# Two of four units turned by squares, exponentials one step earlier, and a new order on VectorE, in a two-layer attention kernel

## Chip, cores and metric

The kernel runs on the 8 cores of one Trainium2 chip. Each core works on 8 of the 64 batch elements, and the cores exchange nothing. The metric is the device time of the slowest core in microseconds (us). An engine is called by its profile name: PE (TensorE), DVE (VectorE), ACT (ScalarE), POOL (GpSimd), SP (the queue that issues the DMAs).

## What is computed

Two transformer layers over x (64 x 128 rows x 128), each with self attention, cross attention over a context of 77 rows of 96, and a gated feed-forward part. Everything is float32.

```
x = cross_attention(layer_norm(x, g1, b1), layer_norm(x, g1, b1), Wq1, Wk1, Wv1, Wo1, bo1) + x
x = cross_attention(layer_norm(x, g2, b2), context, Wq2, Wk2, Wv2, Wo2, bo2) + x
h, gate = split(layer_norm(x, g3, b3) @ Wff1 + bff1)
x = h * gelu(gate) @ Wff2 + bff2 + x
# in an attention: 16 heads of 64, softmax(q k^T / 8) v, then @ Wo + bo
```

## The kernel before

The attention of one batch element (16 heads) is cut into four **units** of four heads, q = 0 to 3. A layer has 32 units of self attention and 32 of cross attention, and each unit has its **step** S. Steps 0 to 63 of a layer are the units, steps 64 to 72 are mostly feed-forward, and step 73 is step 0 of the next layer. Each engine has its own instruction queue, written out by hand as a loop over the steps; within a queue the order is fixed, and engines meet through semaphores.

What happens to unit k of step S, before:

- step S, PE: `make_scores`, three matmuls into one of two score banks `sc_ps` (line 684). It needs the exponentials of unit k-2 to be done with the bank (line 673).
- step S, DVE: `nmax`, the negated row maximum over the bank (line 977), the first thing that DVE does in a step.
- step S+1 (`EXP_LAG` 1), ACT: four exponentials with row sums (line 835), the first thing that ACT does in a step. DVE then takes the reciprocals of the sums (line 1001), and POOL normalises `probs` (line 547).
- step S+3 (`T_LAG`): `probs` is turned. For q = 1 to 3 PE transposes four 128x128 blocks into `tr_ps` (line 695) and ACT copies them to `pt` (line 846). For q = 0 (`BY_SQUARES` 1) DVE turns 32x32 squares into `sq` (line 955), and SP stores `sq` to DRAM (line 435) and, once the values of the batch before are weighed, fetches the squares in their new places into `pt_sq` with one DMA for each column of squares (4 in self, 3 in cross attention, line 441).
- at q = 3, step S+4 (`PV_LAG`): PE `weigh_values`, 32 matmuls (line 716), which wait for every `pt` and `pt_sq` of the batch. ACT copies the first half of the result to `ot` and DVE the second (line 394).
- step S+5: PE `project` (line 728). DVE adds the result to x and takes row statistics (lines 928, 933). In cross attention, but for the last batch element, the second half of the projection and the addition come at step S+6.

**Items** are the other work, placed on steps by the tables of `Plan`: the folded key weights `w` (ACT rounds `w_hi`, line 809, DVE takes the rest `w_lo`, line 886), the products `p` of the weights (`a_hi`, `a_lo`), the values `v` (DVE copies them, line 895), and the rows `x` (turned by PE, then `xt_hi` on ACT and `xt_lo` on DVE). In each step one item is "first", before the turning, the others are the "rest", behind turning, weighing and projection; rows come last. Items share three PSUM banks. ACT's queue in a step is: exponentials of S-1, first item, copy of the turned block, first half of `ot`, late rows and the rest. DVE's is: maximum, first item, reciprocals, squares, second half of `ot`, the rest, addition to x with statistics, normalised rows.

In the lean half of cross attention (steps 48 to 63) there are no `w` items, since the second group of four batch elements has its weights by then.

Of the kernel before, what the change touches and what calls it, by code (L numbers as in the profile page):

```python
# [5 lines left out]
F32 = mybir.dt.float32  # L6
# [6 lines left out]
P = 128  # L13
# [3 lines left out]
HG = 4  # L17
UPB = HEADS // HG
BY_SQUARES = 1
BY_PE = UPB - BY_SQUARES  # L20
LAYERS = 2
# [9 lines left out]
EXP_LAG, T_LAG, PV_LAG, Y_LAG = 1, 3, 4, 5  # L31
# [17 lines left out]
CROSS_W_AT = ([-7] + 4 * [-6] + [-4] + 3 * [-3] + 3 * [-2] + 2 * [-1] + 2 * [1],  # L49
              [2, 3, 4, 4, 5, 5, 6, 7, 8, 8, 9, 9, 10, 11, 12, 13])  # L50
# [23 lines left out]
class Plan:  # L74
# [13 lines left out]
    def __init__(self):  # L88
# [10 lines left out]
        for L in range(LAYERS):  # L99
# [12 lines left out]
            for g in range(1, SELF.groups):  # L112
# [15 lines left out]
            self.rows(cross + 6, L, 1, 1)  # L128
# [9 lines left out]
            for n in range(2):  # L138
                for b in range(B):
                    for half in range(2):  # L140
                        late = 1 if n else half if b % 2 else 0
                        self.put(base + n * UNITS + b * UPB + 1 + late, ("v", L, n, b, half))
# [82 lines left out]
def block_kernel(nc, x_in, ctx_in, wqk, wv, wo, bo, par, w1, w2, turns, out):  # L225
# [20 lines left out]
    with ctx:  # L246
# [39 lines left out]
        sq = sb("sq", [P, SQUARES, BY_SQUARES * HG, SQUARE])  # L286
        pt_sq = sb("pt_sq", [P, SQUARES, BY_SQUARES * HG, SQUARE])
# [43 lines left out]
        turned, pt_s, squares_turned, stored, moved = sem("turned"), sem("pt_s"), sem("squares_turned"), sem("stored"), sem("moved")  # L331
# [26 lines left out]
        def wait_probs_free(engine, k):  # L358

            if k % UPB < BY_SQUARES:  # L360
                engine.wait_ge(squares_turned, k // UPB * BY_SQUARES + k % UPB + 1)
            else:
                engine.wait_ge(turned, turned_by_pe(k))

# [33 lines left out]
        def _(sp):  # L398
# [3 lines left out]

            def load_wv(L, n):
# [24 lines left out]
            def move_squares(L, n, b):  # L428

                ab = att_batch(L, n, b)  # L430
                sp.wait_ge(squares_turned, (ab + 1) * BY_SQUARES)
                squares = PHASES[n].squares
                if ab:
                    sp.wait_ge(moved, moved_by(ab - 1))
                sp.dma_start(turns[:, 0:squares], sq[:, 0:squares].rearrange("p j h c -> p j (h c)")).then_inc(stored, 16)
                sp.wait_ge(stored, 16 * (ab + 1))
                if ab:
                    sp.wait_ge(pv, 2 * ab)
                for j in range(squares):
                    rows = min(SQUARE, (PHASES[n].J - j * SQUARE + 15) // 16 * 16)  # L440
                    sp.dma_start(pt_sq[j * SQUARE:j * SQUARE + rows].rearrange("c i h x -> c i (h x)"),
                                 turns[:, j].rearrange("(i c) x -> c i x", i=SQUARES)[0:rows]).then_inc(moved, 16)

            for S in STEPS:
                L, T = divmod(S, PERIOD)
                if L < LAYERS and S >= 0:
                    if T == 0:
                        sp.wait_ge(item_made, done("p", L, 0, 1, 1))
                        load_raw(L, 1, 0)
                        load_raw(L, 1, 1)  # L450
                    if T == 2:
# [4 lines left out]
                    if T == 3 and L:  # L456
                        sp.wait_ge(y_half, 2 * att_batch(L, 0, 0))
                        load_wo(L, 1)
                    if T == 28:
                        sp.wait_ge(item_made, done("p", L, 1, 1, 1))  # L460
                        sp.dma_start(raw_f, w1[L]).then_inc(f1_in, 16)
                    if T == 28 and L + 1 < LAYERS:
                        splits_done(("wv", L, 1, 1))
                        load_wv(L + 1, 0)
                    if T == UNITS + 12 and L + 1 < LAYERS:
                        sp.wait_ge(y_half, 2 * att_batch(L, 1, 0))
                        load_wo(L + 1, 0)
                    if T == UNITS + 19 and L + 1 < LAYERS:
                        splits_done(("f1", L, 0, 1))
                        load_raw(L + 1, 0, 0)  # L470
# [622 lines left out]
```

## Time and profile before

| | us |
|---|---|
| median of three runs (lowest, highest) | 435.31 (435.17, 435.97) |
| profiled execution, its own time | 434.61 |
| its span on the slowest core | 432.8 |
| spans of the other cores | 431.4 to 432.8 |
| PE, ACT, DVE, POOL busy | 420.8, 333.0, 313.7, 171.1 |

The profiled execution took 434.61 us, 0.7 below the median of the runs, and its span is 1.8 shorter than it. The granted clock of TensorE is 1.00 on every core but one (0.999), which is its upper level of 2.4 GHz. A busy share says how long an engine had an instruction, not who waited for it.

### The profile page before, as it was taken

The page shows a single profiled execution, that of the slowest core. Times are in us where ns is not written, and L with a number is a line of the kernel's source. Part 1 is how long each engine was busy: PE and PEld are TensorE (multiplying, and loading weights), DVE is VectorE, ACT ScalarE, POOL GpSimd, SP SyncE. Part 2 cuts the span into 40 slices and gives each one's busy share as a digit, 9 for nine tenths or more (in the row PEclk, how much of TensorE's full clock was granted, in tenths as well). Part 3 has the DMA queues.
Part 4 walks back from the last instruction along what each step waited for, and adds up shares of the span by engine and source line. Part 5 has one row for each costly group of instructions (what it writes and reads, how often), then busy time and mean ns, then how long its engine had stood idle before and what let it go on. Part 6 is the DMA issues. An engine that isn't in the chain of part 4 may idle for free.

```text
span 432.8 us, 10613 instructions; the slowest of 8 cores (431.4 to 432.8 us)
## 1 busy us (share of the span) xinstructions
PE 420.8 (97%) x3574; PEld 377.8 (87%) x3574; DVE 313.7 (72%) x780; ACT 333.0 (77%) x1343; POOL 171.1 (40%) x220
## 2 busy tenths in 40 slices
PE   7989999999999999999999999999999999999997
PEld 7878888888997998888988889898899898898897
DVE  2978777797767866865779876869776777676554
ACT  2787887888887888886367978788898788889722
POOL 2546553424232754531222546434433332635220
PEclk9999999999999999999999999999999999999999
DMA  7932011110410134110022111110131111111101
GB/s 194 243 116 63 32 27 48 50 52 29 142 46 17 41 95 144 39 53 17 0 86 87 48 51 51 48 48 28 27 97 51 35 35 37 35 52 50 35 3 48
DMA packets 24374, 25.98 MB, mean 60 GB/s; under 512 B 3648, under 2 KB 19520, under 8 KB 24320
## 3 DMA queue, kind: packets, MB, share of 16 engines
q1 hardware_dynamic: 24320, 25.30, 19.7%
q8 instruction: 29, 0.48, 0.5%
q14 instruction: 25, 0.20, 0.2%
HBM read 17.42 MB, written 7.86 MB: 58 GB/s over the span
## 4 chain that ended last, share of the span: by engine, by line
PE 86%; DVE 5%; DMA 3%; ACT 3%; issue 1%; SPq 1%; POOL 1%; DVEq 0%
PE ot_ps L716 14%; PE ot_ps L728 13%; PE it_ps L560 9%; PE tr_ps L695 9%; PE it_ps L562 8%; PE it_ps L561 8%; PE sc_ps L560 7%; PE sc_ps L561 6%; PE sc_ps L562 6%; PE tr_ps L743 2%; DMA x<-in_x 2%; PE ot_ps L743 2%; PE it_ps L618 1%; ACT probs L835 1%; PE it_ps L580 1%
## 5 line engine op out<-in xcount | busy, mean ns | idle before, releaser
L547 POOL TENSOR_TENSOR probs<-probs,rrec 128x308 f32<-128x308 f32 (+1 forms) x128 | 111.5, 871 | 193.6 <-DVE rrec L1001 193.3
L835 ACT ACTIVATE probs<-sc_ps,nmax 128x128 f32<-128x128 f32 (+1 forms) x512 | 170.8, 355 | 2.5 <-DVE nmax L977 2.1
L835 ACT ACTIVATION_READ_ACCUMULATOR probs<-sc_ps,nmax 128x1 f32 x512 | 109.4, 214 | 0.0
L886 DVE TENSOR_TENSOR w_lo<-it_ps,w_hi 128x312 fp32r<-128x312 f32 (+1 forms) x128 | 73.7, 583 | 34.0 <-ACT w_hi L809 32.6
L809 ACT CAST w_hi<-it_ps 128x312 fp32r<-128x312 f32 (+1 forms) x128 | 64.8, 510 | 29.4 <-PE it_ps L562 26.4
L977 DVE TENSOR_REDUCE nmax<-sc_ps 128x4 f32<-128x308 f32 (+1 forms) x128 | 73.3, 573 | 10.2 <-PE sc_ps L562 9.5
L846 ACT COPY pt<-tr_ps 128x512 f32<-128x512 f32 (+1 forms) x96 | 56.9, 593 | 18.3 <-PE tr_ps L695 17.3
L728 PE MATMUL ot_ps<-wo_sb,ot 128*128 128x128 f32 x512 | 64.7, 275 | 0.0
L728 PEld LDWEIGHTS ot_ps<-wo_sb,ot 128*128 128x128 f32 x512 | 60.8, 192 | 0.0
L695 PE MATMUL tr_ps<-ident,probs 128*128 128x128 f32 (+1 forms) x384 | 57.7, 272 | 0.0
L560 PE MATMUL sc_ps<-w_hi,xt_hi 128*128 128x312 f32 (+1 forms) x128 | 51.5, 402 | 2.3 <-ACT probs L835 2.3
L695 PEld LDWEIGHTS tr_ps<-ident,probs 128*128 128x128 f32 (+1 forms) x384 | 47.7, 143 | 4.9
L716 PE MATMUL ot_ps<-pt,v_sb 128*64 128x128 f32 (+1 forms) x768 | 47.4, 273 | 0.0
L895 DVE COPY v_sb<-it_ps 128x512 f32<-128x512 f32 (+1 forms) x64 | 42.7, 677 | 4.7 <-PE it_ps L562 3.3
L561 PE MATMUL sc_ps<-w_lo,xt_hi 128*128 128x312 f32 (+1 forms) x128 | 45.0, 351 | 0.0
L562 PE MATMUL sc_ps<-w_hi,xt_lo 128*128 128x312 f32 (+1 forms) x128 | 44.8, 350 | 0.0
L716 PEld LDWEIGHTS ot_ps<-pt,v_sb 128*64 128x64 f32 (+1 forms) x768 | 43.1, 137 | 0.0
L560 PE MATMUL it_ps<-xt_hi,a_hi 128*128 128x256 f32 x128 | 38.0, 297 | 2.1 <-DVE xt_lo L919 1.4
L562 PE MATMUL it_ps<-xt_hi,a_lo 128*128 128x256 f32 x128 | 36.1, 282 | 0.0
L561 PE MATMUL it_ps<-xt_lo,a_hi 128*128 128x256 f32 x128 | 36.0, 282 | 0.0
L560 PEld LDWEIGHTS sc_ps<-w_hi,xt_hi 128*128 128x128 f32 x128 | 24.1, 189 | 9.7 <-ACT probs L835 3.7
L394 ACT COPY ot<-ot_ps 128x512 f32<-128x512 f32 x32 | 18.7, 585 | 14.7 <-PE ot_ps L716 14.7
(100 smaller groups left out, 772.7 us busy)
## 6 DMA issues: line engine op xcount, KB each, us to landing
pt_sq<-turns SPq DMA_DIRECT2D x96, 64.0 KB, 2.0
turns<-sq SPq DMA_DIRECT2D x16, 256.0 KB, 2.0
turns<-sq SPq DMA_DIRECT2D x16, 192.0 KB, 1.9
raw<-in_wqk SPq DMA_DIRECT2D x4, 512.0 KB, 5.8
wo_sb<-in_wo SPq DMA_DIRECT2D x4, 512.0 KB, 8.0
raw<-in_wqk SPq DMA_DIRECT2D x4, 448.0 KB, 8.8
hid<-in_wv SPq DMA_DIRECT2D x2, 512.0 KB, 6.8
raw<-in_w SPq DMA_DIRECT2D x2, 512.0 KB, 4.6
```

Of the source, the lines that this page charges most:

```text
L547: nc.gpsimd.tensor_tensor(pr, pr, rrec[:, k % PRING, :].unsqueeze(2).to_broadcast([P, HG, J]), ALU.mult).then_inc(probs_normed, 1)
L560: nc.tensor.matmul(out_, l_hi, r_hi, start=True, stop=False)
L561: nc.tensor.matmul(out_, l_hi, r_lo, start=False, stop=False)
L562: return nc.tensor.matmul(out_, l_lo, r_hi, start=False, stop=True)
L695: ins = nc.tensor.transpose(tr_ps[0:J, t * P:(t + 1) * P], probs[:, k % PRING, t, 0:J], ident[:])
L716: ins = nc.tensor.matmul(ot_ps[half][DH * (h % 2):DH * (h % 2) + DH, col:col + P], v_sb[0:J, ab % VRING, h * DH:(h + 1) * DH], turned_h, s ...
L728: ins = nc.tensor.matmul(y_ps[:, 0:P], ot[:, half, ch, :], wo_sb[:, n, c, :], start=(c == 0), stop=(c == CHUNKS - 1))
L809: nc.scalar.copy(w_hi[:, w_slot(g), cols], src[:, 0:ph.HI * ph.GJ]).then_inc(item_hi_s, 1)
L835: ins = nc.scalar.activation(probs[:, k % PRING, t, 0:ph.J], sc_ps[k % 2][:, t * ph.JP:t * ph.JP + ph.J], ACT.Exp, bias=nmax[:, k % PRING, ...
L846: nc.scalar.copy(pt[0:J, q - BY_SQUARES, :], tr_ps[0:J, :]).then_inc(pt_s, 1)
L886: nc.vector.tensor_tensor(w_lo[:, w_slot(g), cols], src[:, 0:ph.HI * ph.GJ], w_hi[:, w_slot(g), cols].bitcast(F32), ALU.subtract).then_inc ...
L977: nc.vector.tensor_reduce(nmax[:, k % PRING, :], sc_ps[k % 2][:, 0:HG * ph.JP].rearrange("p (h j) -> p h j", h=HG)[:, :, 0:ph.J], AX.X, AL ...
```

## The change

`BY_SQUARES` is 2: units q = 0 and q = 1 are both turned by squares, each with its own half of `pt_sq`, its own place in DRAM and its own semaphores, and `sq` is a ring of two. PE turns q = 2 and q = 3 only. The squares come at step S+2 (`SQUARES_LAG`) on DVE and SP; SP stores q = 0 at one step, and at the next stores q = 1 and fetches both. ACT takes the exponentials of unit k in its own step S, behind the late rows of the step before and the first item, ahead of the copy of the turned block. DVE begins a step with squares, then the reciprocals of the unit before, then the maximum. Values of cross attention are made at the first and third step of a batch element and not both at the third; weight items, rows and weight loads have new steps, and four of the loads are issued in halves on two steps. Weighing waits for the values and the squares of each half by itself.

```diff
-BY_SQUARES = 1
+BY_SQUARES = 2
+SQ_RING = 2
-EXP_LAG, T_LAG, PV_LAG, Y_LAG = 1, 3, 4, 5
+RECIP_LAG, SQUARES_LAG, T_LAG, PV_LAG, Y_LAG = 1, 2, 3, 4, 5
...
-                for s, count in enumerate((0, 0, 3, 1, 0, 1, 2, 1)):
+                for s, count in enumerate(SELF_W_AT[g]):     # {1: (0,0,2,1,1,2,1,1), 2: (0,0,3,1,1,1,1,1), 3: (0,0,3,1,1,2,0,1)}
...
# SP
+            def fetch_squares(L, n, b, q, k):
+                squares, j_rows = PHASES[n].squares, PHASES[n].J
+                sp.wait_ge(stored[q], 16 * (k // UPB + 1))
+                if k >= UPB:
+                    sp.wait_ge(pv, 2 * att_batch(L, n, b))
+                for j in range(squares):
+                    rows = min(SQUARE, (j_rows - j * SQUARE + 15) // 16 * 16)
+                    sp.dma_start(pt_sq[j * SQUARE:j * SQUARE + rows, q],
+                                 turns[q, :, j].rearrange("(i c) x -> c i x", i=SQUARES)[0:rows]).then_inc(moved[q], 16)
...
-                unit = unit_at(S - T_LAG)
-                if unit and unit[3] == BY_SQUARES - 1:
-                    move_squares(*unit[:3])
+                unit = unit_at(S - SQUARES_LAG)
+                if unit and unit[3] < BY_SQUARES:
+                    L, n, b, q, k = unit
+                    store_squares(*unit)
+                    if q:
+                        fetch_squares(L, n, b, q - 1, k - 1)
+                    if q == BY_SQUARES - 1:
+                        fetch_squares(*unit)
...
# ACT
-                unit = unit_at(S - EXP_LAG)
+                for it in plan.late.get(S - 1, []) + plan.first.get(S, []):
+                    item_hi(it)
+                unit = unit_at(S)
                 if unit:
                     exponentials(*unit)
-                for it in plan.first.get(S, ()):
-                    item_hi(it)
...
# DVE
+                unit = unit_at(S - SQUARES_LAG)
+                if unit and unit[3] < BY_SQUARES:
+                    turn_squares(*unit)
+                unit = unit_at(S - RECIP_LAG)
+                if unit:
+                    k = unit[4]
+                    dve.wait_ge(exps, k + 1)
+                    nc.vector.reciprocal(rrec[:, k % PRING, :], rsum[:, k % PRING, :]).then_inc(recips, 1)
                 unit = unit_at(S)
```

**DVE in the lean half of cross attention.** In layer 0, from the copy of `ot` that follows the weighing through most of one batch element. `nmax` is the maximum of the step, `rrec` the reciprocals, `v_sb` the values. Before:

```order
L394 COPY ot<-ot_ps 128x512 [waits y_half,pv]
L977 TENSOR_REDUCE nmax<-sc_ps 128x4 [waits scores]
L1001 RECIPROCAL rrec<-rsum 128x4 [waits exps]
L977 TENSOR_REDUCE nmax<-sc_ps 128x4 [waits scores]
L1001 RECIPROCAL rrec<-rsum 128x4 [waits exps]
L928 TENSOR_TENSOR x<-x,ot_ps 128x128 [waits x_biased,y_half]
L933 BN_STATS stats<-x 128x6 [waits resid]
L977 TENSOR_REDUCE nmax<-sc_ps 128x4 [waits scores]
L895 COPY v_sb<-it_ps 77x512 [waits pv,item_made]
L1001 RECIPROCAL rrec<-rsum 128x4 [waits exps]
```

After, from the same copy:

```order
L400 COPY ot<-ot_ps 128x512 [waits y_half,pv]
L1011 RECIPROCAL rrec<-rsum 128x4 [waits exps]
L1017 TENSOR_REDUCE nmax<-sc_ps 128x4 [waits scores]
L926 COPY v_sb<-it_ps 77x512 [waits pv,item_made]
L1011 RECIPROCAL rrec<-rsum 128x4 [waits exps]
L1017 TENSOR_REDUCE nmax<-sc_ps 128x4 [waits scores]
L959 TENSOR_TENSOR x<-x,ot_ps 128x128 [waits x_biased,y_half]
L964 BN_STATS stats<-x 128x6 [waits resid]
L987 STREAM_TRANSPOSE sq<-probs 128x4x3x32 [waits stored0,probs_normed]
L1011 RECIPROCAL rrec<-rsum 128x4 [waits exps]
L1017 TENSOR_REDUCE nmax<-sc_ps 128x4 [waits scores]
```

Reciprocals, which wait for the exponentials of the unit before, now stand ahead of the maximum and not behind it, and the squares stand ahead of both.

**ACT at the same place.** The rows from one copy of `ot` to the second copy of a turned block. Before:

```order
L394 COPY ot<-ot_ps 128x512 [waits y_half,pv]
L835 ACTIVATE probs,rsum<-sc_ps,nmax 128x77 [waits turned,nmax_s]
L835 ACTIVATE probs,rsum<-sc_ps,nmax 128x77 x3
L846 COPY pt<-tr_ps 77x512 [waits pv,turned]
L835 ACTIVATE probs,rsum<-sc_ps,nmax 128x77 [waits squares_turned,nmax_s]
```

After:

```order
L400 COPY ot<-ot_ps 128x512 [waits y_half,pv]
L867 ACTIVATE probs,rsum<-sc_ps,nmax 128x77 [waits squares_turned,nmax_s]
L867 ACTIVATE probs,rsum<-sc_ps,nmax 128x77 x3
L867 ACTIVATE probs,rsum<-sc_ps,nmax 128x77 [waits squares_turned,nmax_s]
L867 ACTIVATE probs,rsum<-sc_ps,nmax 128x77 x3
L878 COPY pt<-tr_ps 77x512 [waits pv,turned]
```

One copy of a turned block per batch element is gone, and the exponentials behind the copy of `ot` are those of the step that follows the weighing, not those of the step of the weighing.

**ACT in a step of self attention with three `w` items**, after; PE has just made the scores of this step:

```order
L867 ACTIVATE probs,rsum<-sc_ps,nmax 128x128 [waits turned,nmax_s]
L867 ACTIVATE probs,rsum<-sc_ps,nmax 128x128 x3
L878 COPY pt<-tr_ps 128x512 [waits pv,turned]
L841 CAST w_hi<-it_ps 128x512 [waits item_made] x3
L867 ACTIVATE probs,rsum<-sc_ps,nmax 128x128 [waits turned,nmax_s]
```

And DVE in the same step:

```order
L1017 TENSOR_REDUCE nmax<-sc_ps 128x4 [waits scores]
L917 TENSOR_TENSOR w_lo<-it_ps,w_hi 128x512 [waits item_hi_s] x3
L987 STREAM_TRANSPOSE sq<-probs 128x4x4x32 [waits stored1,probs_normed]
L1011 RECIPROCAL rrec<-rsum 128x4 [waits exps]
L1017 TENSOR_REDUCE nmax<-sc_ps 128x4 [waits scores]
```

The first `w_hi` of a step stands ahead of its exponentials; those of the rest stand behind exponentials that wait for this step's own maximum. (The third `w_hi` of the row x3 is already the first item of the next step.)

## Rows read from the trace of the kernel before

**Rows 1.** The page: busy time of PE, and the chain that ended last, by engine.
```profile
PE 420.8 (97%) x3574; PEld 377.8 (87%) x3574; DVE 313.7 (72%) x780; ACT 333.0 (77%) x1343; POOL 171.1 (40%) x220
PE 86%; DVE 5%; DMA 3%; ACT 3%; issue 1%; SPq 1%; POOL 1%; DVEq 0%
```
**Rows 2.** Chain in order of time (start us, us, what): exponentials, one turning, weighings of layer 0.
```profile
18.37 1.41 ACT probs L835 x8
...
36.79 1.97 PE ot_ps L716 x32
...
88.87 1.90 PE ot_ps L716 x32
...
95.41 0.44 PE tr_ps L695 x4
...
137.98 1.90 PE ot_ps L716 x32
...
158.10 1.90 PE ot_ps L716 x32
...
191.87 1.90 PE ot_ps L716 x32
...
202.85 1.90 PE ot_ps L716 x32
```
**Rows 3.** One group of instructions by form, ACT: count | busy us, mean ns | idle before.
```profile
L809 ACT CAST w_hi<-it_ps 128x512 fp32r<-128x512 f32 x64 | 37.7, 592 | 17.3 <-PE it_ps L562 14.7
```
**Rows 4.** Groups by form, DVE.
```profile
L886 DVE TENSOR_TENSOR w_lo<-it_ps,w_hi 128x512 fp32r<-128x512 f32 x64 | 43.7, 688 | 16.4 <-ACT w_hi L809 15.8
L977 DVE TENSOR_REDUCE nmax<-sc_ps 128x4 f32<-128x512 f32 x64 | 43.4, 679 | 1.4 <-PE sc_ps L562 0.8
L955 DVE STREAM_TRANSPOSE sq<-probs 128x512 f32<-128x512 f32 x16 | 10.9, 681 | 0.0
L955 DVE STREAM_TRANSPOSE sq<-probs 128x384 f32<-128x384 f32 x16 | 8.9, 554 | 0.0
```
**Rows 5.** Timeline of the lean half, layer 1 (start us, us, engine line op).
```profile
368.17 0.66 PE L716 MATMUL ot_ps<-pt_sq,v_sb 77*64 77x128 f32 x8
...
370.18 0.69 DVE L394 COPY ot<-ot_ps 128x512 f32<-128x512 f32 x1 [0.55 <-PE ot_ps L716]
...
370.80 0.48 DVE L977 TENSOR_REDUCE nmax<-sc_ps 128x4 f32<-128x308 f32 x1
...
371.72 0.33 ACT L835 ACTIVATE probs<-sc_ps,nmax 128x77 f32<-128x77 f32 x1
...
372.81 1.06 PE L728 MATMUL ot_ps<-wo_sb,ot 128*128 128x128 f32 x8
...
373.00 0.58 ACT L846 COPY pt<-tr_ps 77x512 f32<-77x512 f32 x1
373.08 0.18 DVE L1001 RECIPROCAL rrec<-rsum 128x4 f32<-128x4 f32 x1
...
373.90 0.29 DVE L928 TENSOR_TENSOR x<-x,ot_ps 128x128 f32<-128x128 f32 x1 [0.65 <-PE ot_ps L728]
...
374.14 0.39 PE L560 MATMUL it_ps<-wv_hi,c_hi 96*77 96x512 f32 x1
...
374.37 0.39 PE L561 MATMUL it_ps<-wv_lo,c_hi 96*77 96x512 f32 x1
```
**Rows 6.** Timeline, start of layer 1: maximum, and the exponentials that wait for it.
```profile
227.21 0.68 DVE L977 TENSOR_REDUCE nmax<-sc_ps 128x4 f32<-128x512 f32 x1
...
227.93 0.37 ACT L835 ACTIVATE probs<-sc_ps,nmax 128x128 f32<-128x128 f32 x1 [0.39 <-DVE nmax L977]
```
**Rows 7.** Busy time by stretch (PE, PEld, DVE, ACT, POOL), granted clock, DMA share, GB/s.
```profile
129.00:138.00 9.00, 8.03 (x57) 6.78 (x57) 6.67 (x23) 6.30 (x31) 3.29 (x5) 1.00 0.07 20
```
**Rows 8.** Waits: engine line <- engine: us in total, times, longest.
```profile
DVE w_lo L886 <- ACT w_hi L809: 32.6, 67, 2.1
...
ACT probs L835 <- DVE nmax L977: 2.1, 5, 0.6
```
**Rows 9.** The page: DMA issues, count, size and median us to landing.
```profile
pt_sq<-turns SPq DMA_DIRECT2D x96, 64.0 KB, 2.0
```

More of the change, by code:

```diff
@@ L127, in __init__ @@
             self.products(cross - 5, L, 1, 1)
-            self.rows(cross + 6, L, 1, 1)
+            self.rows(cross + 8, L, 1, 1)
             for g, steps in enumerate(CROSS_W_AT):
@@ L140, in __init__ @@
                     for half in range(2):
-                        late = 1 if n else half if b % 2 else 0
-                        self.put(base + n * UNITS + b * UPB + 1 + late, ("v", L, n, b, half))
+                        self.put(base + n * UNITS + b * UPB + (2 * half if n else 1 + half * (b % 2)), ("v", L, n, b, half))
         order = {"a": 1, "p": 2, "w": 3, "v": 4, "x": 5}
@@ L330, in block_kernel @@
         scores, nmax_s, exps, recips, probs_normed = sem("scores"), sem("nmax_s"), sem("exps"), sem("recips"), sem("probs_normed")
-        turned, pt_s, squares_turned, stored, moved = sem("turned"), sem("pt_s"), sem("squares_turned"), sem("stored"), sem("moved")
+        turned, pt_s, squares_turned = sem("turned"), sem("pt_s"), sem("squares_turned")
+        stored, moved = ([sem(f"{what}{i}") for i in range(BY_SQUARES)] for what in ("stored", "moved"))
         pv, y_half = sem("pv"), sem("y_half")
@@ L861, in _ @@
                 unit = unit_at(S - PV_LAG)
-                late = plan.late.get(S - 1, []) + plan.rest.get(S, [])
                 if unit and unit[3] == UPB - 1:
                     copy_weighed(act, nc.scalar.copy, att_batch(*unit[:3]), 0)
-                for it in late:
+                for it in plan.rest.get(S, ()):
                     item_hi(it)
@@ L949, in turn_squares @@
             def turn_squares(L, n, b, q, k):
-                ab, squares = att_batch(L, n, b), PHASES[n].squares
+                squares, m = PHASES[n].squares, squares_no(k)
                 dve.wait_ge(probs_normed, k + 1)
-                if q == 0 and ab:
-                    dve.wait_ge(stored, 16 * ab)
-                nc.vector.transpose(sq[:, 0:squares, HG * q:HG * (q + 1), :].rearrange("p j t c -> p t j c"),
+                if m >= SQ_RING:
+                    before, times = (m - SQ_RING) % BY_SQUARES, (m - SQ_RING) // BY_SQUARES + 1
+                    dve.wait_ge(stored[before], 16 * times)
+                nc.vector.transpose(sq[:, m % SQ_RING, 0:squares].rearrange("p j (t c) -> p t j c", c=SQUARE),
                                     probs[:, k % PRING, :, 0:squares * SQUARE].rearrange("p t (j c) -> p t j c", c=SQUARE)
```

104 lines of the change are left out of this document (53 added, 51 removed).

## The prediction

> **What bounds the kernel now.** I read the page's busy times first: PE is busy 420.8 of 432.8 us, and the chain that ended last is 86% PE [rows 1]. In that chain the reader should see weighing follow weighing with PE work between: in the lean half of cross attention four intervals between weighings take 191.87-158.10 = 33.8 us, 8.4 each [rows 2]. So PE is the bound, and DVE and ACT are slack. The question is whether they stay so.
>
> **What PE saves.** One group of four transposes holds PE for 0.44 us [rows 2]. One such group per batch element goes, 2 layers x 16 elements = 32 groups: 32 x 0.44 = 14.1 us. If PE stayed the bound everywhere, the profiled execution of 434.6 us would become 420.5. ACT loses 32 copies of 0.58 [rows 5]; DVE gains 32 squares of 0.68 and 0.55 [rows 4], 19.8 us on an engine with over 100 us free. All of it would be covered. The Trainium skill, VectorE: DVE Perf Modes, "Rules for kernel authors", advises TensorE for a full 128x128 transpose, since VectorE turns only 32x32 blocks. By it the move would lose; here PE's 0.44 us is on the bound and DVE's 0.68 was not, so by the row alone it would gain.
>
> **What the new order adds: a ring between ACT and DVE.** Before, DVE takes maximum k and only then waits for the exponentials of k-1, while ACT does those and has k's maximum ready when it comes to k. After, reciprocals k-1 (which wait for exponentials k-1) stand ahead of maximum k, and exponentials k wait for that maximum in the same step. The ring is exponentials -> reciprocals -> maximum -> exponentials, and no two units overlap in it. Its length in cross attention: exponentials to reciprocals 373.08-371.72 = 1.36; reciprocals to the next DVE instruction 0.10 (my estimate from the 0.18 row, whose end the next one overlaps); maximum 0.48 and 0.04 to ACT (227.93 less the end of 227.21+0.68) [rows 5, 6], with rounding 1.96 us a step. In self attention exponentials are 1.41 [rows 2], the maximum 0.68 [rows 4]: 2.3 us a step. PE's mean step would be 7.9/4 = 1.98 in the lean half and 3.1 in self attention. That looks just enough, but three things lengthen the ring.
>
> **(a) Weighing waits for the ring.** The copy of unit q=3's turned block stands on ACT behind exponentials that are now one unit later, and weighing waits for the copy. One lean batch element from the start of a weighing, t = 0: ot's second half starts at 2.01 (370.18-368.17) and DVE is free at 2.63 (370.80-370.18) [rows 5]; reciprocals 0.10, maximum 0.50, so exponentials of the first unit at 3.23; of the second at 3.23+1.96 = 5.19. For the third, DVE has more to do. Now PE starts the second half of the projection 372.81-368.17 = 4.64 after the weighing; one group of transposes (0.44) leaves this path and values, three matmuls 374.37-374.14 = 0.23 apart, enter it: 4.64-0.44+0.69 = 4.89. The addition to x follows 373.90-372.81 = 1.09 later [rows 5], at 5.98; with the statistics it takes 0.53 and the squares 0.48 (my estimates: the durations, each less the 0.07 by which DVE starts the next early), so reciprocals are at 6.99, against 6.55 by the ring, and exponentials at 7.59; then 1.28 to the copy (373.00-371.72), 0.58 of copy [rows 5] and 0.05 to PE. The next weighing starts at 9.50. Against 8.44 that is +1.1 per element, and 9.06 (+0.6) if the addition were early. Four elements a layer: +4.3.
>
> **(b) Items of the "rest" stand inside the ring.** Their w_hi comes behind the exponentials and the copy, their w_lo behind that, and DVE reaches squares, reciprocals and the next maximum only then. In self attention from exponentials to exponentials: 1.37 + copy 0.49 (it overlaps the next by 0.1) + w_hi 0.59 + 0.06 + w_lo 0.62 + values 0.62 (like ot's copy, 370.80-370.18) + squares 0.60 + reciprocals 0.10 + maximum and handover 0.72 = 5.2 us, from the durations of [rows 3 to 5], against 2.3 for a bare step. Before, the exponentials ran under this, since their maximum was ready; DVE already waits 32.6 us for w_hi [rows 8], but that lay beside PE's work.
>
> **(c) ot's first half** waits on ACT for exponentials of its own step, and PE's projection waits for it: where (b) has made them late, PE stands again.
>
> **The sum by stretch,** worked like (a), laid on the weighings of layer 0 [rows 2]:
> - First exponentials to first weighing (steps 0 to 7): now 36.79-18.27 = 18.5 (the chain shows the exponentials from 18.37 on). After, seven steps of the ring: 4.0, 5.35, 4.1 (each with rest items), 2.3, 2.3, 5.35, and 2.0 to the weighing = 25.4. +6.8.
> - Steps 8 to 23: now 88.87-36.79 = 52.1. Two pairs of elements: 25.7, where PE nearly keeps its pace (24.6 of work plus the stall of the projection), and 28.5, where the sixth step has a double item and is 5.5: 54.2. +2.1.
> - Steps 24 to 39, where 16 cross weights are made in up to three a step: now 137.98-88.87 = 49.1. The four intervals come to 18.9, 15.8, 13.7 and 14.5; the first holds a step of 6.2 (products, values and four normalised rows ahead of the next maximum), a projection that waits 3.6 for ot, and ring steps of 5.4 and 4.5. 62.9, +13.8.
> - Steps 40 to 47: now 20.1; after 12.9 and 11.3. +4.1.
> - Steps 48 to 63: +4.3 from (a). The last interval to 202.85 and the feed-forward steps, which have hardly any unit in the ring: 0 within 1 either way.
> Sum per layer +31.1; the second layer repeats the pattern, its first stretch +0.5 less. Two layers: +61.7. These sums contain PE's saving, since PE's work was counted without the 32 groups. **434.6 + 61.7 = 496 us.** The median of the runs stands 0.7 above the profiled execution, which I leave inside the rounding.
>
> **What the trace doesn't show.** The fetches double, 112 to 224, of 64 KB and less. In the lean half six issues of about 0.42 us and a landing of 2.0 [rows 9] are 4.5 us after a weighing ends, against 7.5 free until the next: nothing, and even in the old rhythm 6.5 are free. Only a landing three times as long would show. Halved loads and later ones: they are issued some steps ahead of their splits; from -1 us (a store no longer queued behind 0.5 MB of loads) to +3 (a split late once); I take 0. Exponentials in their own step free the score banks earlier; what that could give is bounded by the 12 us in which PE is idle now [rows 1], most of it at the start and the end, and it is inside the stretches worked above. PE now idles in stretches of 1 to 4 us. In the window 129 to 138 it is busy 8.03 of 9 us at a granted clock of 1.00 [rows 7], and I count no loss. The Trainium skill, TensorE: Matmul & The Clock Gate, "What's actually happening", says that throttled is the default and activity lifts it; by it, the long gaps of steps 16 to 31 could bring PE down to 1.2 GHz for a while, and the time above my sum. No row here shows the lower level.
>
> **Rivals.**
> 1. *PE stays the bound.* If ACT and DVE kept ahead, because ring and items overlap more than the fixed order tells me, the time is 420.5, with one or two us of new waits 420 to 428. It decides where the ring's step stays under PE's: for it speaks that 1.96 and 1.98 are equal and 2.3 is well under 3.1; against it that the copy for weighing now stands behind the third exponentials, which costs, even with a free ring, 0.50+0.06+1.28+0.58+0.05 = 2.5 us behind the third scores, where PE has 0.69+0.44 and one more set of scores (some 0.5, from the 1.86 left in 4.64 for two of them and half a projection) to do: 0.8 us of stall, more than the 0.44 saved. Chance 0.07.
> 2. *The ring binds only in cross attention,* and the rest items hurt half as much as I say since banks and PE run ahead: (a) 2 x 4.3, steps 40 to 47 2 x 4.1, half of the stretch 24 to 39 2 x 6.9, start 2 x 3.4, less 0.44 x 16 in self attention: 434.6+8.6+8.2+13.8+6.8-7 = 465; with the start and the self steps free, 450. Chance 0.13.
> 3. *The costs cancel.* Saving 14.1 against (a) and steps 40 to 47 alone, 16.8: within 3 us of now, and within 0.2% (0.9 us, about what a measurement of this kernel can tell from no change) only by luck. Chance 0.02.
> 4. *Ring plus a fall of the clock or late squares,* above 520. Chance 0.06.
>
> **How the numbers follow.** The forecast case, the full ring, has 0.72 and spans 475 to 520: 21 of the 61.7 us off for overlaps I missed, 24 more for stalls that feed one another. To hold 8 in 10 the range takes in the upper part of rival 2: 455 to 520. Faster 0.07 + 0.01, same 0.02, slower 0.90.
>
> **What would show it.** In the changed profile PE's busy share should fall to about 83 to 87%, and ACT's waits for nmax, 2.1 us in all now [rows 8], should be among the longest, with DVE's waits for exponentials and for w_hi. PE should wait for pt at the weighing and for ot's first half at the projection. Weighings in the lean half should be 9.5 apart, those of steps 23 to 27 about 19. The chain that ended last should lose its 86% PE to ACT and DVE. If weighings are 8 apart in the lean half, (a) is wrong; if steps 0 to 7 take 18 us again, (b) is.

## Result and profile after

| | before | after |
|---|---|---|
| median of the runs made side by side (lowest, highest), us | 435.39 (435.17, 435.97) | 514.22 (512.69, 515.08) |
| profiled execution, its own time, us | 434.61 | 514.92 |
| its span on the slowest core, us | 432.8 | 512.8 |
| spans of the other cores, us | 431.4 to 432.8 | 505.8 to 508.6 |
| mean granted clock of TensorE, by core | 0.999 to 1.000 | 0.953 to 0.966 |

The ratio after/before is 1.180, 95% interval 1.177 to 1.184: the changed kernel is slower by 79 us. The forecast was 496, in a range of 455 to 520. In one execution of experiment 8 and one of experiment 11 the cores of one die ran at a lower clock than the others, and these two are left out of the times given there.

The page of the changed kernel: busy time by engine, the granted clock in 40 slices, the chain that ended last by engine, the costliest group, and the fetches of squares. It answers to [rows 1] and [rows 9].

```profile
PE 438.8 (86%) x3446; PEld 382.7 (75%) x3446; DVE 326.1 (64%) x812; ACT 316.2 (62%) x1311; POOL 171.2 (33%) x220
...
PEclk9989999988999998798999899997999997988999
...
PE 43%; ACT 26%; DVE 21%; issue 8%; DMA 1%; SPq 0%; DVEq 0%; ACTq 0%
...
L867 ACT ACTIVATE probs<-sc_ps,nmax 128x128 f32<-128x128 f32 (+1 forms) x512 | 171.0, 350 | 91.9 <-DVE nmax L1017 89.9
...
pt_sq<-turns SPq DMA_DIRECT2D x192, 64.0 KB, 2.1
```

PE has 128 instructions fewer and yet 18 us more busy time. A lower clock is in this: one element of 74 matmuls keeps PE busy for 9.71 us at a granted clock of 0.85 (core 4) and for 8.14 us at 1.00 (core 0), rows below. ACT stood idle for 91.9 us ahead of the exponentials, nearly all of it until a maximum. In the chain PE has half of its old 86%, and ACT and DVE have the rest.

The waits of the changed kernel (engine, line, what it waited for: us in total, times, longest), in answer to [rows 8]:

```profile
ACT probs L867 <- DVE nmax L1017: 89.9, 80, 3.2
...
DVE w_lo L917 <- ACT w_hi L841: 69.5, 62, 2.0
...
PE ot_ps L748 <- ACT pt L878: 25.0, 22, 1.8
...
PE ot_ps L760 <- ACT ot L400: 16.9, 16, 1.9
DVE rrec L1011 <- ACT probs L867: 14.0, 24, 1.0
```

The wait of the exponentials rose from 2.1 to 89.9 us and that of `w_lo` from 32.6 to 69.5. Two waits of PE that were not among its waits before are the ones that lengthen the chain: weighing (L748) for the copy of a turned block, and the projection (L760) for the first half of `ot`. No wait for a DMA is among the long ones.

The groups by form, which answer to [rows 3] and [rows 4]:

```profile
L917 DVE TENSOR_TENSOR w_lo<-it_ps,w_hi 128x512 fp32r<-128x512 f32 x64 | 43.5, 687 | 26.9 <-ACT w_hi L841 26.6
L1017 DVE TENSOR_REDUCE nmax<-sc_ps 128x4 f32<-128x512 f32 x64 | 42.4, 663 | 0.6 <-PE sc_ps L593 0.6
...
L841 ACT CAST w_hi<-it_ps 128x512 fp32r<-128x512 f32 x64 | 37.1, 600 | 18.7 <-PE it_ps L593 18.2
...
L987 DVE STREAM_TRANSPOSE sq<-probs 128x512 f32<-128x512 f32 x32 | 22.3, 698 | 0.0
```

Single instructions of DVE and ACT took nearly what they did (687 against 688 ns, 663 against 679, 600 against 592, 698 against 681). What grew is the time between them.

**One lean batch element, instruction by instruction.** The timeline of the changed kernel, layer 0, core 4 (start us, us, engine line op, in brackets the idle time before and its releaser). It answers to [rows 5]:

```profile
222.43 1.09 PE L748 MATMUL ot_ps<-pt_sq,v_sb 77*64 77x128 f32 x16 [1.21 <-ACT pt L878]
...
224.44 0.69 DVE L400 COPY ot<-ot_ps 128x512 f32<-128x512 f32 x1 [1.95 <-PE ot_ps L748]
...
225.62 0.33 ACT L867 ACTIVATE probs<-sc_ps,nmax 128x77 f32<-128x77 f32 x1 [1.28 <-DVE nmax L1017]
...
227.33 1.06 PE L760 MATMUL ot_ps<-wo_sb,ot 128*128 128x128 f32 x8
227.60 0.33 ACT L867 ACTIVATE probs<-sc_ps,nmax 128x77 f32<-128x77 f32 x1 [0.65 <-DVE nmax L1017]
...
228.42 0.29 DVE L959 TENSOR_TENSOR x<-x,ot_ps 128x128 f32<-128x128 f32 x1 [0.85 <-PE ot_ps L760]
...
229.44 0.14 DVE L1011 RECIPROCAL rrec<-rsum 128x4 f32<-128x4 f32 x1
...
229.97 0.33 ACT L867 ACTIVATE probs<-sc_ps,nmax 128x77 f32<-128x77 f32 x1 [0.57 <-DVE nmax L1017]
...
231.19 0.58 ACT L878 COPY pt<-tr_ps 77x512 f32<-77x512 f32 x1
...
231.82 0.44 PE L748 MATMUL ot_ps<-pt_sq,v_sb 77*64 77x128 f32 x4 [1.20 <-ACT pt L878]
```

Read it as times after the weighing, measured against what part (a) worked out: second half of `ot` 2.01 (2.01), first exponentials 3.19 (3.23), second half of the projection 4.90 (4.89), second exponentials 5.17 (5.19), addition 5.99 (5.98), reciprocals 7.01 (6.99), third exponentials 7.54 (7.59), copy 8.76 (8.87), next weighing 9.39 (9.50). This is the last of the four elements; the other three are in the next rows.

**The lean elements at two clocks.** Windows from weighing to weighing of the changed kernel, core 4: the four elements of layer 0 and the last interval of each layer (stretch and its length, then busy us of PE, PEld, DVE, ACT and POOL with counts, granted clock, DMA share, GB/s), ordered as printed:

```profile
188.30:198.13 9.83, 8.41 (x78) 7.42 (x78) 6.42 (x19) 7.07 (x36) 5.23 (x8) 1.00 0.27 74
198.13:209.45 11.32, 9.71 (x74) 8.18 (x74) 6.29 (x21) 6.74 (x35) 3.78 (x6) 0.85 0.41 112
209.45:222.43 12.98, 11.74 (x79) 10.17 (x79) 7.90 (x21) 7.26 (x36) 4.26 (x6) 0.74 0.36 98
222.43:231.82 9.39, 8.15 (x74) 6.99 (x75) 5.51 (x16) 6.74 (x35) 2.81 (x5) 1.00 0.25 79
231.82:243.95 12.13, 12.13 (x82) 10.25 (x83) 4.79 (x13) 6.94 (x17) 2.09 (x4) 0.86 0.15 45
...
482.38:492.92 10.54, 10.54 (x82) 8.96 (x82) 4.79 (x13) 6.94 (x17) 2.10 (x4) 1.00 0.17 51
```

The last interval of a layer, all PE work, takes 12.13 in layer 0 at 0.86 and 10.54 in layer 1 at 1.00. A clock of 0.85 here is a mean: the trace's own records of the granted clock hold 1.00 (2.4 GHz) and 0.50 (1.2 GHz) and nothing between.

The second and the fourth element have 74 matmuls each, but not the same work: DVE has 21 instructions in one and 16 in the other. What the clock does is seen by taking the same elements on another core of the same execution. Core 0, second and third element and the last interval of layer 0:

```profile
199.65:209.43 9.78, 8.14 (x74) 6.98 (x75) 6.19 (x21) 6.74 (x35) 3.77 (x6) 1.00 0.45 129
209.43:219.23 9.80, 8.55 (x79) 7.39 (x79) 7.68 (x21) 7.26 (x36) 4.28 (x6) 1.00 0.54 113
228.62:239.17 10.55, 10.55 (x82) 8.96 (x83) 4.78 (x13) 6.94 (x17) 2.09 (x4) 1.00 0.17 51
```

At 1.00 the four elements take 9.8, 9.8, 9.8 and 9.4 us; on core 4 the second took 11.32 at 0.85 and the third 12.98 at 0.74.

### The profile page after: what moved, and what is told of

Its sections match the earlier page's. It is cut to its first block, busy times and chain, and to the rows that moved or that the text cites. A ratio compares the mean times of both kernels' runs of the same rounds, so it can differ in the third digit from the quotient of the medians.

```text
span 512.8 us, 10542 instructions; the slowest of 8 cores (505.8 to 512.8 us)
## 1 busy us (share of the span) xinstructions
PE 438.8 (86%) x3446; PEld 382.7 (75%) x3446; DVE 326.1 (64%) x812; ACT 316.2 (62%) x1311; POOL 171.2 (33%) x220
## 4 chain that ended last, share of the span: by engine, by line
PE 43%; ACT 26%; DVE 21%; issue 8%; DMA 1%; SPq 0%; DVEq 0%; ACTq 0%
ACT probs L867 17%; PE ot_ps L760 13%; PE ot_ps L748 6%; DVE nmax L1017 5%; DVE sq L987 4%; ACT pt L878 4%; ACT w_hi L841 3%; PE sc_ps L591 3%; PE it_ps L591 3%; DVE v_sb L926 3%; PE it_ps L593 3%; PE it_ps L592 3%; DVE w_lo L917 3%; PE tr_ps L726 3%; PE sc_ps L592 3%
## 5 line engine op out<-in xcount | busy, mean ns | idle before, releaser
L867 ACT ACTIVATE probs<-sc_ps,nmax 128x128 f32<-128x128 f32 (+1 forms) x512 | 171.0, 350 | 91.9 <-DVE nmax L1017 89.9
L917 DVE TENSOR_TENSOR w_lo<-it_ps,w_hi 128x312 fp32r<-128x312 f32 (+1 forms) x128 | 73.6, 582 | 69.7 <-ACT w_hi L841 69.5
L867 ACT ACTIVATION_READ_ACCUMULATOR probs<-sc_ps,nmax 128x1 f32 x512 | 106.1, 207 | 0.0
L760 PE MATMUL ot_ps<-wo_sb,ot 128*128 128x128 f32 x512 | 73.1, 297 | 16.9 <-ACT ot L400 16.9
L760 PEld LDWEIGHTS ot_ps<-wo_sb,ot 128*128 128x128 f32 x512 | 68.5, 210 | 24.7 <-ACT ot L400 18.7
L748 PE MATMUL ot_ps<-pt_sq,v_sb 128*64 128x128 f32 (+1 forms) x512 | 36.2, 285 | 25.0 <-ACT pt L878 25.0
L748 PEld LDWEIGHTS ot_ps<-pt_sq,v_sb 128*64 128x64 f32 (+1 forms) x512 | 28.1, 140 | 32.5 <-ACT pt L878 30.5
L926 DVE COPY v_sb<-it_ps 128x512 f32<-128x512 f32 (+1 forms) x64 | 43.2, 681 | 12.1 <-PE it_ps L593 11.8
L726 PE MATMUL tr_ps<-ident,probs 128*128 128x128 f32 (+1 forms) x256 | 39.9, 279 | 4.2 <-ACT pt L878 3.6
L987 DVE STREAM_TRANSPOSE sq<-probs 128x512 f32<-128x512 f32 (+1 forms) x64 | 40.3, 629 | 0.0
L726 PEld LDWEIGHTS tr_ps<-ident,probs 128*128 128x128 f32 (+1 forms) x256 | 30.9, 146 | 11.6 <-issue 10.0
L878 ACT COPY pt<-tr_ps 128x512 f32<-128x512 f32 (+1 forms) x64 | 37.8, 591 | 1.8 <-PE tr_ps L726 1.8
L400 DVE COPY ot<-ot_ps 128x512 f32<-128x512 f32 x32 | 21.9, 685 | 23.8 <-PE ot_ps L748 23.7
```

The costliest lines, as they stand in the source:

```text
L726: ins = nc.tensor.transpose(tr_ps[0:J, t * P:(t + 1) * P], probs[:, k % PRING, t, 0:J], ident[:])
L748: ins = nc.tensor.matmul(ot_ps[half][DH * (h % 2):DH * (h % 2) + DH, col:col + P], v_sb[0:J, ab % VRING, h * DH:(h + 1) * DH], turned_h, s ...
L760: ins = nc.tensor.matmul(y_ps[:, 0:P], ot[:, half, ch, :], wo_sb[:, n, c, :], start=(c == 0), stop=(c == CHUNKS - 1))
L867: ins = nc.scalar.activation(probs[:, k % PRING, t, 0:ph.J], sc_ps[k % 2][:, t * ph.JP:t * ph.JP + ph.J], ACT.Exp, bias=nmax[:, k % PRING, ...
L917: nc.vector.tensor_tensor(w_lo[:, w_slot(g), cols], src[:, 0:ph.HI * ph.GJ], w_hi[:, w_slot(g), cols].bitcast(F32), ALU.subtract).then_inc ...
L987: nc.vector.transpose(sq[:, m % SQ_RING, 0:squares].rearrange("p j (t c) -> p t j c", c=SQUARE), probs[:, k % PRING, :, 0:squares * SQUARE ...
```

## Experiments

All were timed beside the kernel before, which gave 435 us each time. The kernels that move ACT's queue are named by this queue in one step: **E** exponentials, **T** copy of the turned block, **O** first half of `ot`, **R** the rest items. After the first items the changed kernel has E T O R.

**1. Are the reciprocals the link of the ring?** The changed kernel, with DVE's reciprocals behind the maximum and the first item:

```diff
 # DVE, in each step
-                unit = unit_at(S - RECIP_LAG)
-                if unit:
-                    k = unit[4]
-                    dve.wait_ge(exps, k + 1)
-                    nc.vector.reciprocal(rrec[:, k % PRING, :], rsum[:, k % PRING, :]).then_inc(recips, 1)
                 unit = unit_at(S)
...
+                unit = unit_at(S - RECIP_LAG)
+                if unit:
+                    k = unit[4]
+                    dve.wait_ge(exps, k + 1)
+                    nc.vector.reciprocal(rrec[:, k % PRING, :], rsum[:, k % PRING, :]).then_inc(recips, 1)
```

> The changed kernel with the reciprocals back behind the maximum and the first item on DVE; exponentials stay in their own step. Theory 'ring': the ring exponentials, reciprocals, maximum is cut, but the copy for the weighing and the rest items still stand behind exponentials of their own step: 450 to 485 us. Rival 'squares' or 'places': within 10 us of 514.

Measured: 517.01 us (516.7 to 518.4), ratio 1.190 (1.188 to 1.192). That is 2.8 us slower than the change itself and outside the 450 to 485 expected: a miss. It lies where the rivals 'squares' and 'places' had it, within 10 us of 514; experiments 2 to 4 rule these out. Waits and one lean element of this kernel (core 7):

```profile
ACT probs L867 <- DVE nmax L1012: 95.8, 91, 3.1
DVE w_lo L917 <- ACT w_hi L841: 75.4, 65, 1.9
```

```profile
226.43 0.33 ACT L867 ACTIVATE probs<-sc_ps,nmax 128x77 f32<-128x77 f32 x1 [0.75 <-DVE nmax L1012]
...
227.94 0.48 DVE L1012 TENSOR_REDUCE nmax<-sc_ps 128x4 f32<-128x308 f32 x1 [0.57 <-PE sc_ps L593]
...
228.46 0.33 ACT L867 ACTIVATE probs<-sc_ps,nmax 128x77 f32<-128x77 f32 x1 [0.68 <-DVE nmax L1012]
```

With the reciprocals out of its way the maximum waits for PE's scores, and the exponentials come 2.03 us apart, against 1.98 before the edit. PE's own step is the limit there, which fits the two nearly equal lengths of the prediction (1.96 and 1.98). Where rest items stand in a step, DVE's `w_lo` is ahead of the next maximum, and it waits for a `w_hi` that is queued behind the exponentials: the ring closes without the reciprocals. They are not what costs 79 us.

**2. Is it ACT's order?** The changed kernel with ACT's queue of before (exponentials of the unit before at the head of the step), DVE's new order kept:

```diff
 # ACT, in each step
-                for it in plan.late.get(S - 1, []) + plan.first.get(S, []):
-                    item_hi(it)
-                unit = unit_at(S)
+                unit = unit_at(S - 1)
                 if unit:
                     exponentials(*unit)
+                for it in plan.first.get(S, ()):
+                    item_hi(it)
...
-                for it in plan.rest.get(S, ()):
+                for it in plan.late.get(S - 1, []) + plan.rest.get(S, []):
                     item_hi(it)
```

> The changed kernel with ACT's order of before (exponentials of the unit before at the start of a step, late rows behind the copy of ot); DVE keeps squares and reciprocals ahead of the maximum. Theory 'ring': the ring is still closed, but copies and rest items now lie beside it and not in it (1.96 us of ring a step in cross attention, 2.3 in self): 425 to 450 us. If the loss is the reciprocals' place on DVE alone: above 480. Rival 'squares' or 'places': within 10 us of 514.

Measured: 423.73 us (423.42 to 427.38), ratio 0.977 (0.973 to 0.981), a little below what was expected of it. This one edit gives back 90.5 us, and the kernel is 2.3% faster than the kernel before. Its page and waits:

```profile
PE 408.8 (97%) x3446; PEld 366.3 (87%) x3446; DVE 326.8 (77%) x812; ACT 319.0 (76%) x1311; POOL 170.9 (41%) x220
```

```profile
ACT probs L867 <- DVE nmax L1017: 20.3, 34, 1.8
DVE w_lo L917 <- ACT w_hi L841: 12.6, 31, 1.2
...
PE ot_ps L748 <- DMA pt_sq<-turns: 1.8, 2, 1.6
```

PE is the bound again at 97%, with a clock of 0.999 to 1.000 on all cores. The last row hardly stood in the kernel before (once, 0.5 us): weighing waited twice for the fetched squares.

**3. Both old orders.** Experiment 2 with DVE's reciprocals and squares behind the first item as well:

```diff
+# DVE, behind the maximum and the first item
+                unit = unit_at(S - RECIP_LAG)
+                if unit:
+                    k = unit[4]
+                    dve.wait_ge(exps, k + 1)
+                    nc.vector.reciprocal(rrec[:, k % PRING, :], rsum[:, k % PRING, :]).then_inc(recips, 1)
+                unit = unit_at(S - SQUARES_LAG)
+                if unit and unit[3] < BY_SQUARES:
+                    turn_squares(*unit)
```

> Two units by squares, the new item places and halved loads, but the orders of the kernel before: ACT takes the exponentials of a unit in the next step, DVE takes the maximum first, then the first item, the reciprocals and behind them the squares. Theory 'ring' (the order on ACT and DVE is the whole loss, the squares save PE time): 418 to 436 us. Rival 'squares' (twice the squares, their DMAs or DVE's load cost the time): 495 to 520. Rival 'places' (the items' new steps cost it): above 480.

Measured: 426.33 us (423.84 to 427.63), ratio 0.979 (0.975 to 0.983): as expected, and not to be told from experiment 2. So with ACT's old order DVE's order is worth nothing measurable either way.

**4. The steps of the items.** Experiment 3 with the items placed on the steps of before:

```diff
-                for s, count in enumerate(SELF_W_AT[g]):
+                for s, count in enumerate((0, 0, 3, 1, 0, 1, 2, 1)):
...
-            self.rows(cross + 8, L, 1, 1)
+            self.rows(cross + 6, L, 1, 1)
```

> As the kernel with the old orders and two units by squares, and also the weights', rows' and values' steps of the kernel before. Theory 'ring': PE-bound, 420 to 430 us (434.6 less up to 14.1 for 32 groups of transposes). Rival 'squares': 495 to 520.

Measured: 427.54 us (426.39 to 428.28), ratio 0.983 (0.981 to 0.985), whose interval overlaps that of experiment 3. With the old orders the new placing is worth 1 us or nothing. The halved loads stay in all these kernels and were not tested by themselves.

**5 to 7. A ladder on ACT's queue.** The exponentials stay in their own step, but what others wait for is moved ahead of them, one group more in each kernel. The third edit of the ladder, in whole; the first two move T alone, and T and O:

```diff
 # ACT, behind the late rows and the first items
-                unit = unit_at(S)
-                if unit:
-                    exponentials(*unit)
...
                 unit = unit_at(S - T_LAG)
                 if unit and unit[3] >= BY_SQUARES:
                     copy_turned(*unit)
                 unit = unit_at(S - PV_LAG)
                 if unit and unit[3] == UPB - 1:
                     copy_weighed(act, nc.scalar.copy, att_batch(*unit[:3]), 0)
...
                 for it in plan.rest.get(S, ()):
                     item_hi(it)
+                unit = unit_at(S)
+                if unit:
+                    exponentials(*unit)
```

> The changed kernel; on ACT only the copy of the turned block is moved ahead of the exponentials of the same step. Theory 'own step' (what stands on ACT behind exponentials that wait for their own step's maximum is late, whatever DVE's order): weighing no longer waits for the exponentials, about 1 us for each of 32 batch elements, and the 0.5 us of the copy leaves some 20 ring steps; with the clock that comes back, 455 to 485 us. If DVE's chain alone decides: above 505.

> As the run before, and the first half of ot is copied ahead of the exponentials too. 'Own step': the projection no longer waits for late exponentials (about 17 us of waits in the changed kernel), 430 to 465 us, below the run before. Rival: ot's copy now waits for the weighing in front of the exponentials, which makes those late in the step of the weighing; then not faster than the run before.

> As the run before, and the rest items too: exponentials are the last thing ACT does in their own step. 'Own step': no w_lo is behind own-step exponentials any more, 420 to 430 us, as with the exponentials at the start of the next step (423.7). If the gain there came from another part of that edit (late rows), above 440.

| ACT's queue | us (lowest, highest) | ratio (95%) | granted clock by core |
|---|---|---|---|
| E T O R (the change) | 514.22 (512.69, 515.08) | 1.180 (1.177, 1.184) | 0.953 to 0.966 |
| T E O R | 499.41 (498.62, 501.81) | 1.148 (1.144, 1.152) | 0.959 to 0.969 |
| T O E R | 459.18 (457.59, 461.65) | 1.055 (1.051, 1.060) | 0.984 to 0.996 |
| T O R E | 424.89 (423.14, 426.34) | 0.976 (0.972, 0.980) | 0.996 to 1.000 |

The steps are 14.8, 40.2 and 34.3 us, 89.3 in all. Together they undo the whole loss with the exponentials still in their own step: it is their place in the step that costs, not the step. The clock rises along the ladder, so a part of each step is its return and not a price of the order alone. The second and third kernels came within their ranges. The first fell short of what was expected; its waits show why:

```profile
DVE w_lo L917 <- ACT w_hi L841: 63.3, 62, 1.8
ACT probs L867 <- DVE nmax L1017: 60.4, 55, 3.2
...
PE ot_ps L760 <- ACT ot L400: 30.4, 23, 2.7
```

With the copy ahead, weighing starts sooner, but PE then waits 30.4 us for `ot` instead of 16.9: part of the gain of the prediction's part (a) turned into more of its part (c). With `ot` ahead as well (core 1), neither wait is among the long ones, and what is left is the ring through the rest items:

```profile
ACT probs L867 <- DVE nmax L1017: 57.7, 63, 2.4
DVE w_lo L917 <- ACT w_hi L841: 55.2, 46, 1.7
...
PE it_ps L591 <- DVE w_lo L917: 11.0, 23, 1.2
```

And with the rest items ahead too (core 5), these waits are as short as in experiment 2:

```profile
ACT probs L867 <- DVE nmax L1017: 19.5, 34, 1.8
...
DVE w_lo L917 <- ACT w_hi L841: 13.7, 34, 1.2
```

Where the time went, by the starts of weighings in layer 0 (us; the n-th weighing of the layer is Wn, the profiled execution's slowest core):

| | first exponentials to W1 | W1 to W5 | W5 to W9 | W9 to W11 | W11 to W15 | W15 to W16 |
|---|---|---|---|---|---|---|
| before | 18.5 | 52.0 | 49.1 | 20.1 | 33.8 | 11.0 |
| predicted | 25.4 | 54.2 | 62.9 | 24.2 | 38.0 | 11.0 |
| after, E T O R | 25.3 | 54.7 | 64.9 | 25.4 | 43.5 | 12.1 |
| after, clock near 1.00 | 24.9 | 54.6 | 62.1 | 25.4 | 38.8 | 10.5 |
| T E O R | 23.8 | 55.4 | 65.1 | 27.0 | 36.2 | 10.9 |
| T O E R | 23.0 | 51.5 | 54.5 | 23.4 | 36.8 | 10.5 |
| T O R E | 18.0 | 49.7 | 47.1 | 19.3 | 36.0 | 12.1 |

The row "after, clock near 1.00" takes each interval between weighings from the core on which it was shortest; the clock there was 0.98 in W5 to W6 and 1.00 in the others.

The first step of the ladder shows in the lean half: 43.5 to 36.2 in layer 0 and 41.9 to 36.2 in layer 1, 13.0 of the 14.8 us. Of the 7.3 in layer 0 the order itself gave 38.8-36.2 = 2.6; the rest came with the clock, which was 1.00 in this half on all cores once the copy stood ahead. The second shows where `w` items are made, and in the lean half too: seven of its eight cores take 33.6 to 35.1 there, and only the slowest, in the table, 36.8. The third shows everywhere but in the lean half, which has next to no rest items.

**8 and 9. Can PE's clock be priced by keeping it up?** The changed kernel with extra 128x128 matmuls on PE ahead of its waits; their results are never read, so they are added work and nothing else. First eight ahead of the weighing's wait for the copy and eight ahead of the projection's, then five ahead of the weighing's alone:

```diff
+FILL = 8
...
-                pe.wait_ge(pt_s, turned_by_pe(k))
...
+                keep_busy(FILL)
+                pe.wait_ge(pt_s, turned_by_pe(k))
...
+                    if half == 0 and (n, b) != (1, B - 1):
+                        keep_busy(FILL, tr_ps)
```

> The changed kernel, unaltered but for idle work of PE: 8 small matmuls into a free bank before the weighing's wait for the copied blocks and 8 before the projection's wait for ot's first half (0.9 us each, in gaps of 1 to 2 us). Theory 'clock' (0.04 of TensorE's clock is lost through PE's gaps and costs some 15 us): granted clock back to 0.98 or more, 495 to 508 us. If the lower clock hides in gaps that are there anyway: clock up, time 510 to 518. If the filler only adds work: above 518.

> The changed kernel with 5 small matmuls (some 0.55 us) ahead of the weighing's wait alone, where PE waits 1.1 us and more at 22 of 32 weighings. 'Clock': granted clock from 0.963 to 0.975 or more, and 2 to 10 us faster than 514. If the clock's fall hides in waits: the time stays within 3 us. If the projection's gaps set the clock: clock unchanged, time the same or up to 5 us longer.

Measured: 529.41 us (528.65 to 529.73) with the clock at 0.971 to 0.990, and 512.76 (510.74 to 514.59) with 0.957 to 0.980. The first raised the clock, and the matmuls cost more than it gave back; the second raised it on some cores, and its time overlaps that of the changed kernel. Neither isolates the price of the clock.

**10 and 11. The squares by themselves.** `BY_SQUARES` 1 in the kernel of experiment 2, and in the changed kernel:

```diff
-BY_SQUARES = 2
+BY_SQUARES = 1
```

> ACT's order of before with squares and reciprocals ahead of the maximum, as in the run of 423.7 us, but one unit by squares and three by PE. If the 32 groups of transposes are worth their 0.44 us on PE, 14.1 us in all, this takes 434 to 440 us. If DVE and the DMAs had hidden costs of the second squares, under 430.

> The changed kernel with one unit by squares: its orders and places alone. 'Own step': the order costs as much or more without the squares, since ACT has one more copy and PE one more group of transposes: 512 to 535 us. Rival 'squares' (the second squares cost time in the changed kernel): below 505.

Measured: 434.88 us (434.5 to 435.95), ratio 0.998 (0.995 to 1.001), for the kernel of experiment 2 with one unit by squares, within the range expected; and 511.40 (508.18 to 511.78), ratio 1.173 (1.168 to 1.179), for the changed kernel with one. With PE as the bound the second unit by squares is worth 434.88-423.73 = 11.2 us. In the changed kernel it brings nothing: with one unit the kernel is 2.8 us quicker, if anything (the two ratios' intervals just meet), and its clock, 0.960 to 0.983 by core and execution, is a little higher than the changed kernel's 0.953 to 0.973. 511.40 is just under the range expected.

## Why the prediction came out as it did

**Direction and size.** Slower was right and 514 is in the range. The profiled execution took 514.9, which is 18.6 us above the sum (496.3). The range reached so far because of 24 us set aside "for stalls that feed one another"; what filled it was the clock, so that the time lies inside it is partly luck.

**PE's saving.** Predicted 14.1; 11.2 measured where PE is the bound. In those two kernels PE's busy time falls by 421.8-408.8 = 13.0. Late squares, which the prediction put at nothing, are some of the rest: on the slowest core weighing waited 1.8 us for them in experiment 2, 4.7 in experiment 3, and not at all with one unit by squares. In the changed kernel itself no such wait appears. The Trainium skill's rule to turn a 128x128 block on TensorE (VectorE: DVE Perf Modes, "Rules for kernel authors") would have had a loss here; the measurement decides for the squares, where PE is the bound.

**(a), the lean element.** Right to 0.11 us at each of its stations in the last of the four elements, at a granted clock of 1.00. The other three take 9.8 at that clock and not 9.5; (a) worked one element and took it four times, and these have three to five more DVE instructions. Together that is 38.8 against 38.0. That the addition's path and not the ring decides (9.50 against 9.06) was right too: reciprocals start at 7.01 behind the squares, and experiment 1, which cuts the ring, leaves this element at 9.33. The ladder's first step removed PE's wait for the copy (25.0 us to 1.9).

**(b), rest items in the ring.** Predicted 5.2 us from exponentials to exponentials in self attention. One such step of the changed kernel:

```profile
128.25 0.37 ACT L867 ACTIVATE probs<-sc_ps,nmax 128x128 f32<-128x128 f32 x1 [0.60 <-DVE nmax L1017]
...
129.63 0.60 ACT L878 COPY pt<-tr_ps 128x512 f32<-128x512 f32 x1
130.10 0.77 ACT L841 CAST w_hi<-it_ps 128x312 fp32r<-128x312 f32 x2
...
133.34 0.37 ACT L867 ACTIVATE probs<-sc_ps,nmax 128x128 f32<-128x128 f32 x1 [1.07 <-DVE nmax L1017]
```

```profile
130.58 0.87 DVE L917 TENSOR_TENSOR w_lo<-it_ps,w_hi 128x312 fp32r<-128x312 f32 x2 [1.98 <-ACT w_hi L841]
131.37 0.68 DVE L926 COPY v_sb<-it_ps 128x512 f32<-128x512 f32 x1
131.97 0.70 DVE L987 STREAM_TRANSPOSE sq<-probs 128x512 f32<-128x512 f32 x1
...
132.65 0.66 DVE L1017 TENSOR_REDUCE nmax<-sc_ps 128x4 f32<-128x512 f32 x1
```

It takes 133.34-128.25 = 5.09 us, and nearly link by link as (b) had it; its items are two `w` of 128x312 and not one of 128x512, and take together what (b) had for one. The reciprocals take some 0.1 of it. Taking the rest items out of the ring gave 34.3 us, the ladder's last step, some of it the clock's.

**(c), `ot` behind the exponentials.** The mechanism was right, and once the copy stands ahead it is the largest step of the ladder (40.2 us, the clock's part included). Its waits were put at up to 3.6 us; the longest is 1.9.

**The ring's name was wrong.** The step "reciprocals k-1 (which wait for exponentials k-1) stand ahead of maximum k, and exponentials k wait for that maximum" named a true ring, and DVE does wait for exponentials in it (24 times, 14.0 us). But cutting it gains nothing: without it the time is 517, since PE's own step is as long in the lean half and another ring holds where rest items stand. The ring that costs there runs exponentials, `w_hi`, `w_lo`, maximum. The sums hold because (a) and (b) followed every instruction in the queues, and the reciprocals came into them with 0.10 us.

**"I count no loss" was the step that failed.** The prediction named a fall of the clock as possible and gave it to rival 4, but the sum had none. The window of [rows 7] had 1.00, and the changed kernel has 0.953 on core 4. The eight cores ran the same instructions in one execution, and the clock fell in different intervals on different cores, so that one core shows what the other lost. The rows of cores 4 and 0 above give three such pairs: the second lean element 11.32 at 0.85 and 9.78 at 1.00, the third 12.98 at 0.74 and 9.80 at 1.00, the last interval 12.13 at 0.86 and 10.55 at 1.00. From the fifth to the sixth weighing core 4 took 20.97 at 0.89, core 7 19.12 at 0.98.

Taken over the whole kernel, the intervals in which core 4's clock was below 1.00 are 17.1 us longer than the same intervals on the core where each was shortest. That is most of the 18.6 us that the sum lacks. The other cores lost 11.1 to 13.7 us in this way, and without it all eight spans are 494 to 496 us. On core 4 the clock took 512.8x0.047 = 24.1 us of full speed, so one us taken away cost 0.7 us of time. In the lean half it cost 0.9; in the feed-forward stretch between the layers it cost nothing (50.8 us on core 0 at 0.97 and on core 7 at 1.00). A straight line through span and mean clock of the 32 cores of the four executions agrees: 410 us per unit of clock, and 15 us for the mean loss of 0.037.

This is a comparison between cores; no run held the clock alone, and why it fell in one core's interval and not in another's stays open. The Trainium skill says that "activity releases the throttle" (TensorE: Matmul & The Clock Gate, "What's actually happening"). The kernels of the ladder agree in order: PE busy 86% at 0.953 to 0.966, 88% at 0.959 to 0.969, 91% at 0.984 to 0.996, 96% at 0.996 to 1.000. Experiment 8 does not fit into this order, with 92% at 0.971 to 0.990.

**The stretches.** In layer 0 and near a clock of 1.00 the six sums are close: 24.9, 54.6, 62.1, 25.4, 38.8 and 10.5 us against 25.4, 54.2, 62.9, 24.2, 38.0 and 11.0, which is 216.3 against 215.7 in all. The misses of up to 1.2 us cancel in part. So the walk through the queues was sound, and what failed was to leave the clock at 1.00 through the waits that the walk itself had found.

**The rivals.** PE did not stay the bound, the loss was not confined to cross attention, and nothing cancelled. Of the fourth, the fall of the clock on top came and the late squares did not; it ended under its 520.

## What to carry to other kernels

On an engine with an in-order queue, an instruction that waits for work of its own step belongs behind everything in the queue that another engine needs: here that order on ScalarE alone is worth 89 us of 514, with every engine's work unchanged. Work a new order out by following one repeated element through all queues, and then test each link, since a ring on paper need not be the one that binds. When a bound TensorE would come to wait often, put a fall of its clock into the sum: here one us of full speed taken away cost 0.7, and 0.9 in the lean half. Where several cores do the same work, compare them interval by interval before putting a difference down to anything else.

## What the runs showed of the hardware

Waits of PE of 1 to 2 us around weighing and projection came with lean elements at mean clocks of 0.74 and 0.85 beside others at 1.00. Which elements these were differed from core to core and from layer to layer. The cores of one execution, with equal work, had mean clocks of 0.953 to 0.966 and spans of 505.8 to 512.8 us, the slowest core being that with the lowest clock. Twice as many fetches of squares of 64 KB (192 against 96) landed in 2.1 us against 2.0. The version that beats both kernels is that of experiment 2, with two units by squares and the exponentials at the head of the next step, at 423.7 us.
